# Closing the block without GpSimd's drain instruction

### Which function is being tuned?

```python
mod = (_silu(L0_c) @ L0_wmod).reshape(L0_c.shape[0], 6, 1, -1)
sa, ca, ga, sb, cb, gb = (mod[:, 0], mod[:, 1], mod[:, 2], mod[:, 3], mod[:, 4], mod[:, 5])
...
h = _layernorm(x, axis=-1) * (1 + ca) + sa
x = x + ga * _L0_attn_ref(h, L0_attn_Wq, L0_attn_Wk, L0_attn_Wv, L0_attn_Wo)
h = _layernorm(x, axis=-1) * (1 + cb) + sb
x = x + gb * _L0_ffn_ref(h, L0_ffn_gate_w, L0_ffn_w1, L0_ffn_w3, L0_ffn_w2)
```

```python
probs = jax.nn.softmax(router_logits, axis=-1)
topk_vals, topk_idx = jax.lax.top_k(probs, TOP_K)
...
gate = jax.nn.silu(jnp.einsum('td,edf->etf', x, w1))
up = jnp.einsum('td,edf->etf', x, w3)
expert_out = jnp.einsum('etf,efd->etd', gate * up, w2)
y = jnp.einsum('te,etd->td', combine, expert_out)
```

### Which lines change?

The block is made with `no_gpsimd_drain=True`: GpSimd's program then goes from its last instruction to the closing semaphores without a drain instruction. The body of every engine is as before.

```diff
-        block = ctx.enter_context(nc.Block())
+        block = ctx.enter_context(nc.Block(no_gpsimd_drain=True))
```

### What does the profiler show before the change?

One profiled execution on the slowest core, in us unless ns is written; L12 is line 12 of the kernel. 1 busy time (PEld: TensorE's weight loads), 2 busy tenths in 40 slices (PEclk: granted clock), 3 DMA queues, 4 the chain that ended last, 5 costly groups with the idle time before them and its releaser, 6 DMA issues.

```text
span 530.6 us, 9970 instructions
## 1 busy us (share of the span) xinstructions
PE 479.5 (90%) x3406; PEld 350.1 (66%) x3406; DVE 282.8 (53%) x825; ACT 254.5 (48%) x415; POOL 218.6 (41%) x240
## 2 busy tenths in 40 slices
PE   6978989999998989899877999599999999999991
PEld 4432543565545655355436998599999999999980
DVE  3688578768898768787444428722323223232220
ACT  3320557764685547656762474144444444454410
POOL 7610101213520673254162743754354443355521
PEclk8975999999999989899996999799999999999996
DMA  8666147423340725269663143554344445455321
GB/s 285 188 177 186 61 120 180 147 98 82 117 110 1 215 79 140 66 204 343 236 246 100 24 99 92 140 100 71 71 72 79 71 71 130 136 85 91 61 30 20
DMA packets 40513, 63.98 MB, mean 121 GB/s; under 512 B 4612, under 2 KB 31436, under 8 KB 38896
## 3 DMA queue, kind: packets, MB, share of 16 engines
q1 hardware_dynamic: 31440, 48.87, 30.7%
q0 software_dynamic: 9024, 14.47, 15.4%
HBM read 44.05 MB, written 21.38 MB: 123 GB/s over the span
## 4 chain that ended last, share of the span: by engine, by line
PE 69%; DVE 14%; issue 6%; POOL 3%; DMA 3%; ACT 2%; SPq 1%; POOLq 0%; DVEq 0%; ACTq 0%
PE mx L924 26%; PE st L934 11%; PE mx L997 6%; PE pv L1043 5%; PE misc L976 4%; PE st L1026 4%; DVE mx L1322 3%; PE misc L1065 2%; PE st L916 2%; DVE row_max L1326 1%; PE misc L968 1%; PE st L1030 1%; POOL routed_dram L761 1%; PE misc L1077 1%; DMA arena<-split_dram 1%
## 5 line engine op out<-in xcount | busy, mean ns | idle before, releaser
L924 PE MATMUL mx<-arena 128*128 128x128 f32 x1248 | 155.6, 279 | 6.3 <-DVE arena L1229 6.3
L924 PEld LDWEIGHTS mx<-arena 128*128 128x128 f32 x1248 | 151.3, 195 | 8.8 <-DVE arena L1229 7.1
L831 ACT ACTIVATE arena<-st 128x512 f32<-128x512 f32 (+1 forms) x176 | 92.2, 555 | 45.7 <-PE st L1030 44.3
L864 ACT ACTIVATE arena<-arena 128x2048 f32 x37 | 70.7, 1912 | 52.9 <-PE mx L924 52.9
L1235 DVE TENSOR_TENSOR arena<-arena,mx 128x512 f32<-128x512 f32 x39 | 26.8, 688 | 113.1 <-PE mx L924 113.1
L1322 DVE CUSTOM_DVE_ANT_0 mx<-mx,max_mask 128x512 f32<-128x512 f32 (+1 forms) x128 | 78.1, 639 | 13.4 <-PE mx L997 12.2
L997 PE MATMUL mx<-arena 96*128 96x128 bf16 (+3 forms) x256 | 68.6, 324 | 9.7 <-DVE row_max L1326 3.8
L934 PE MATMUL st<-arena 128*128 x312 | 74.1, 380 | 1.6 <-DVE arena L1251 0.9
L698 POOL DMA_INDIRECT sum_dram<-arena x25 | 39.7, 1589 | 62.3 <-DVE arena L1251 55.4
L1026 PE MATMUL st<-arena 99*128 99x512 bf16 (+3 forms) x256 | 62.3, 302 | 0.5 <-ACT arena L831 0.3
L934 PEld LDWEIGHTS st<-arena 128*128 128x128 f32 x312 | 56.3, 190 | 8.1 <-issue 2.0
(11 more groups left out here) (195 smaller groups left out, 574.7 us busy)
## 6 DMA issues: line engine op xcount, KB each, us to landing
arena<-w SPq DMA_DIRECT2D x24, 512.0 KB, 8.5
split_dram<-arena SPq DMA_DIRECT2D x16, 384.0 KB, 2.5
arena<-split_dram SPq DMA_DIRECT2D x16, 384.0 KB, 5.1
arena<-routed_dram SPq DMA_DIRECT2D x39, 129.5 KB, 2.1
arena<-split_dram SPq DMA_DIRECT2D x16, 256.0 KB, 5.5
arena<-split_dram SPq DMA_DIRECT2D x16, 128.0 KB, 5.4
arena<-x SPq DMA_DIRECT2D x3, 512.0 KB, 8.4
arena<-wmod SPq DMA_DIRECT2D x3, 512.0 KB, 6.5
```

The source lines that it names most:

```text
L831: act.activation(probs[k][:, h0:h0 + nh, :], src, ACT.Exp).then_inc(exp_done, 1)
L864: act.activation(up_w[k % 2].rearrange("p c j f -> p (c j f)"), arena[:, bass.ds(e * WCOLS, W2)], ACT.Copy).then_inc(up_w_ready, 1)
L924: ins = pe.matmul(bank[:, i * P:(i + 1) * P], up_w[k % 2][:, which, j, i * P:(i + 1) * P], xg_cols[:, j, :], start=(i == 0 and j == 0), st ...
```

### What were the times without the change?

| quantity | value |
|---|---|
| time, median of 3 runs | 532.1 us (531.67 to 533.75) |
| time of the profiled execution | 532.29 us |
| its span, first to last instruction | 530.6 us |
| TensorE busy | 479.5 us (90%) |
| VectorE busy | 282.8 us (53%) |
| ScalarE busy | 254.5 us (48%) |
| GpSimd busy | 218.6 us (41%) |

### What happened to the run time?

New time over old: 0.989, so faster.

The changed kernel took 527.2 us (median of 4 runs, 525.23 to 528.62) where the kernel before took 531.88 us (4 runs, 530.91 to 533.75): ratio 0.989, 95% interval 0.985 to 0.993. It is faster, by 4.7 us.

A forecast was written before the change was run, and what follows sets the result against it. The prediction took the block's closing, where SyncE waits 5.2 us for GpSimd's drain, as the bound, not the matmuls. Removing 5.1 us from 532.1 gave 527.0 us; it predicted 527.1 us, range 526.0 to 530.8.

The forecast's parts named there:

- The mechanism: At the block's closing: SyncE waits 5.2 us for GpSimd's drain alone; removing the drain leaves about 0.2 us of semaphore exchange.
- almost all of its 9.23 us: GpSimd's closing drain, 521.1 to 530.3 us: nearly all belongs to indirect transfers behind it, some 5 us after the last landing.
- the 3.8 us: Last row store at the program's end: SyncE still waits for its landing, so its 3.8 us stay.
- the sum: Whole kernel: the span falls 5.1 us, from 530.6 to near 525.5; taken from 532.1 us that gives 527.0, 1.0% faster.
- The rival: Behind the span: GpSimd is awaited there too, the 5 us reappear, time stays 532 us; chance 0.25 for within 0.5%.
- The span: Profiled execution up to the closing's end: near 525.5 instead of 530.6 us; the measured time is 1.7 us longer than the span.

### Why was the prediction right?

The prediction was 527.1 us; 527.2 us was measured, and 527.45 us when the change was timed anew. The mechanism was right. That the numbers agree to 0.1 us is luck: single runs of the changed kernel lay between 525.23 and 528.62 us.

- **The cause.** In the kernel before, SyncE saw the last row store land at 525.1 us and then stood 5.2 us at the block's closing, because GpSimd's drain ran to 530.3 us. With that drain gone the wait is 0.2 us. That is the gain: 5.0 us of 532, a ratio of 0.991; measured were 0.989 and 0.992. With two drains written back at the end of GpSimd's program, in the changed closing, the first took 9.23 us and the second 0.05, the wait was 5.2 us again and the kernel took 531.94 us, not to be told from the kernel before (532.48 us beside it).
- **What the drain's time is.** The prediction put almost all of its 9.23 us down to the indirect transfers behind it, since the drain at the program's start takes 0.17 us. This was right for 7.47 us of them; in the other 1.76 us GpSimd was still issuing the last store. Whether the 7.47 us were a wait or work the profile before could not say. They are work: begun after everything had landed, the drain still took 7.46 us and the kernel 534.99 us. The work goes by the indirect transfers issued since the last drain: next to nothing with none (0.05 us for a second drain right behind the first), 6.5 us with 86, 7.5 us with 110, counted from the end of GpSimd's last instruction. A drain also does not end before the last transfer has landed: with one more drain behind every store, those with two transfers behind them ended 0.12 us after the landing. In the kernel before, the 7.5 us began at the issue's end at 522.9 us, and the landing hid the first 2.2 of them.
- **The landing stays.** The prediction left the 3.8 us from the last store's issue to its landing in the sum, rightly: SyncE waits for them in both kernels (issued at 521.32 and 522.57 us, seen landed at 525.1 and 526.4).
- **The rival**, that the work must be finished in any case and reappears behind the span, did not happen. In the runs of the change timed anew the time exceeds the span by 1.66 to 1.76 us; the profiled run before had 1.69 us with the drain inside.
- **What the sum left out.** The span was forecast near 525.5 us; it was 523.5 to 526.9 us over four runs. The body, which is the same program, scatters by more than a microsecond; the profiled run of the changed kernel was 1.3 us behind that of the kernel before at one and the same store, near 380 us, long before the closing.

A page of the Trainium skill bears on the reading. "VectorE: DVE Perf Modes", in "The DRAIN you can't avoid", tells of drains of about 12 ns on all five engines that the runtime puts before and behind a program. The drains here are those of the program's own opening and of its block; whether the page means such drains too it does not say. At the opening those of four engines are of that size (7 to 10 ns), but GpSimd's took 173 ns, and at the closing, behind 110 indirect transfers, 9,231 ns, and VectorE's 497 ns. For these drains the measurement decides: the figure cannot be taken for GpSimd's, nor for a block's closing.

### What carries over to other kernels?

Look at what stands behind the last landing. Drains are not counted as busy, so look for them in the view of the closing's line and as a wait of the engine that arrives first; a drain of GpSimd behind many indirect transfers can end long after them, here 5.2 us. Where the program itself waits for every such transfer by a semaphore, as SyncE does here for all 39 stores, the drain can be left out, or its work be done earlier: one extra drain behind the 25th of 39 stores, where GpSimd had slack, brought 528.56 us, with 532.9 us for the kernel before beside it. A drain behind every store cost 27 us, since each also waits for the landing and so holds up the next gather. What the drain does in its 7.5 us, and so what else a program gives up without it, no run here shows.

### What did the runs show of the hardware?

- GpSimd's drain is work that depends on history: 7.46 us behind 110 transfers with all of them landed, 0.05 us directly behind another drain.
- A drain's record starts before GpSimd is through with the instruction ahead of it, so its length overstates its price: 9.21 us in the record where 16 transfers had been issued, of which 1.5 us outlast the work ahead, and 0.7 us the last landing. The end is what to compare.
- A drain also ends only after the last landing, and by more the more transfers stand behind it: 0.07 us with one, 0.12 with two, 0.4 with 8, 0.7 with 16, 1.1 with 25, and 5.2 with 110. With 110, some 2.2 of its 7.5 us of work lay ahead of the landing, so these figures are not the whole work, and whether that is proportional to the number stays open.
- The transfers differ in kind (row scatters, gathers and accumulating stores), and what in them sets the price stays open: 85 with 32 scatters among them left 7.0 us behind the issue, 86 with 8 scatters 6.5 us.
